# A decoder of two layers on one core: block-diagonal values by DMA, packed transposes and a bank of heads on ScalarE in the first cross attention, and statistics moved into the last phase

## The chip, the cores and the metric

The kernel runs on one core of a Trainium2 chip. The metric is the device time of one execution in microseconds (us). Three runs of the kernel before lie at 2202.43 to 2216.45 us, their median at 2204.71.

## The reference, cut to what matters

x is 64 x 128 x 128 in fp32 (batch, position, channel), the context 64 x 77 x 128, with a mask of valid context positions per batch. Six sublayers follow one another, each added to x and layer-normed without weights: x = layernorm(x + sublayer(x)). They are an attention over the batch axis (softmax of negative squared distances), a masked cross attention, a gated feed-forward part with a mixture of experts, a linear attention, a second cross attention, and a block that routes 63 of the 128 positions of each batch through a small transformer layer. The second sublayer, on which most of the change bears, has 16 heads of 8 channels:

```
v, k, q = context @ Wv.T, context @ Wk.T, x @ Wq.T     per head, 8 x 8 weights
energy = where(mask == 0, -1e20, q . k)                 128 x 77 per batch and head
attention = softmax(energy / sqrt(128), over the 77)
x = layernorm(x + (attention @ v) @ Wo.T + bo)
```

## The kernel before

The kernel is a chain of phases with a barrier between them, each with its own semaphores and one instruction list for each engine. `load` (L93) brings the first weights; `phase_a` (L169) is the first attention, 64 pairs of positions, one a step; `phase_b` (L454) the first cross attention, 64 batches, one a step; `phase_c`, `phase_d` and `phase_e` the three next sublayers; `phase_f` (L1774) the routed block, in four parts of 16 batches that go in two pairs. Then `norm_rows` (L114) computes the constants of the last norm for all 64 batches, and `store_normed` (L2284) normalises x on VectorE and ScalarE (half each) and stores it in eight pieces. x stays in SBUF between the phases.

In phase A all of x is loaded twice, transposed (`xT`) and not (`xa`), in three slices each that SP issues one behind the other; the first four steps use the first slice, and before the steady loop PE waits for all of them (`landed`, 64). Behind them SP issues the weights and the raw context (`CTX`, 2.46 MB) that later phases use.

Phase B is a software pipeline over the batches. `Steps` (L63) runs one body per step n on every engine, and each helper takes the batch that is due there, up to four ahead of n or four behind. What orders the work is the order written into each engine's body, and semaphores between the engines. In step n:

- PE (L610): `scores(n)` (four mask matmuls L580, four score matmuls L583, into four PSUM banks of four heads each, `ps_s`), once VectorE has taken the scores of n-1 away (`sub_sb`); transposes of the probabilities `turn_p(n-3)` 0 and 1 (L593, four heads each, 128 x 77); `attend(n-4)` (L602, 16 matmuls); on even n `keys(n+4)` (L565), which waits for the context load of two batches; `turn(n+3)` (L572), the transpose of a normed x; `turn_p` 2; `output(n-4)` (L608); `turn_p` 3. `turn(n+3)` waits for `rows_in(n+2)`, and for odd n also for `copy_keys(n+3)`.
- ScalarE (L668): `exps(n-1)` L655 over all 16 heads; `rows_in(n+2)` L645; on odd n `copy_keys(n+3)` L650; `copy_p(n-3)` 0 and 1 (L661, the transposes out of PSUM); `entry(n+4)` L639 (the norm of x); `outputs(n-4)` L666; `copy_p` 2 and 3.
- VectorE (L723): `sums(n-2)` L701 and a reciprocal; `centre(n)`: the maximum over the keys (L709) and the subtract from PSUM to `p` (L712); `residual(n-4)` with its statistics.
- GpSimd: `keys(n+2)` (keys spread to four heads), `normalize(n-2)` (L533), `values(n-3)` (the context copied to the padded block form `vpad`), `bias(n+4)`.
- SP (L500): on even n `context(n+4)` (L498), which waits only until PE has read the buffer (`k_ps`); it therefore runs ahead.

At the start of phase B VectorE multiplies three weights with a block mask, PE forms two products of weights, and GpSimd clears `vpad` and `pT`.

In the code, `done(eng, sem, n)` waits until `sem` has counted the work of step n:

```python
def done(eng, sem, n, per=1):
...
    eng.wait_ge(sem, n * per + per)
```

## Time and profile before

| what | us |
| --- | --- |
| median of three runs | 2204.71 |
| the profiled execution, its own time | 2210.97 |
| its span, first to last instruction | 2209.2 |
| steady stretch of phase B, 38 steps | 200.0 |

The profile is of one execution. Engines: PE is TensorE's matmuls, PEld its weight loads, DVE VectorE, ACT ScalarE, POOL GpSimd, SP SyncE, which issues the DMAs here. An arrow in front of a releaser (`<-DVE b_p L712`) names what ended the engine's idle time, and L712 is line 712 of the kernel. Tiles carry the prefix of their phase (`a_`, `b_`, ..., `mod_` for phase F). The granted clock is given as a share of 2.4 GHz.

### The profile page before, as it was taken

The numbers are of one execution on the slowest core, as the hardware profiler recorded it, in microseconds if no ns is written. First come the engines' busy times: TensorE is split into PE (matmuls) and PEld (weight loads), VectorE is DVE, ScalarE is ACT, GpSimd is POOL, SyncE is SP. The second block draws the span as 40 slices with busy tenths as digits, with TensorE's granted clock in tenths as the row PEclk, the third lists the DMA queues.
The fourth block names the chain that finished last, engine by engine and source line by source line (L and its number), as shares of the span: only waits on it lengthen the run. The fifth ranks groups of instructions, "written<-read, shape, count | busy, mean of one in ns | idle before, by whom it ended". The sixth has DMA issues, their size and how long they took to land. (4 is left out here: it accounts for less than half of the span.)

```text
span 2209.2 us, 52958 instructions
## 1 busy us (share of the span) xinstructions
PE 1993.0 (90%) x18311; PEld 1415.6 (64%) x18311; DVE 1449.3 (66%) x3022; ACT 1138.7 (52%) x2060; POOL 771.8 (35%) x737
## 2 busy tenths in 40 slices
PE   6999959999989999999997999989999999994673
PEld 6999837676654444444444774448888888883452
DVE  3777769999964555455445973446777777774665
ACT  3666648888863333333334643335556655653223
POOL 1111146666632333333333430014444444441020
PEclk7999969999988999999999989999999999995766
DMA  7212220000004211111110006753222222221002
GB/s 276 39 20 37 48 66 8 9 7 7 6 1 149 89 74 42 77 77 61 54 77 1 0 2 264 306 198 95 81 81 83 80 83 82 83 60 49 1 1 76
DMA packets 124775, 157.29 MB, mean 71 GB/s; under 512 B 6605, under 2 KB 112077, under 8 KB 114637
## 3 DMA queue, kind: packets, MB, share of 16 engines
q1 hardware_dynamic: 124124, 155.73, 21.7%
q8 instruction: 43, 0.70, 0.1%
q10 hardware_dynamic: 576, 0.59, 0.1%
q14 instruction: 32, 0.25, 0.0%
HBM read 107.26 MB, written 49.05 MB: 71 GB/s over the span
## 5 line engine op out<-in xcount | busy, mean ns | idle before, releaser
L1476 POOL TENSOR_TENSOR e_pn<-e_p,e_rc 128x1232 f32<-128x1232 f32 x64 | 219.4, 3428 | 177.5 <-DVE e_rc L1709 177.5
L840 POOL TENSOR_TENSOR c_gu<-c_tb,c_sg 128x512 f32<-128x512 f32 x128 | 161.9, 1265 | 331.0 <-PE c_ps_y L885 166.5
L974 ACT ACTIVATE c_sg<-c_ps_a 128x512 f32<-128x512 f32 x160 | 95.6, 597 | 239.0 <-PE c_ps_b L870 238.9
L1561 PE MATMUL e_ps<-e_vo,EW 128*128 128x128 f32 x1280 | 175.3, 277 | 2.9 <-ACT EW L1629 2.9
L661 ACT ACTIVATE b_pT<-b_ps_t 77x512 f32<-77x512 f32 x256 | 145.0, 591 | 60.8 <-PE b_ps_t L593 56.0
L1530 PE MATMUL e_ps<-cT,e_g 128*128 (+1 forms) x1024 | 166.8, 296 | 5.2 <-ACT EW L1616 5.2
L869 PE MATMUL c_ps_a<-c_h,w_c_w 128*128 128x512 f32 x320 | 166.7, 603 | 0.0
L870 PE MATMUL c_ps_b<-c_h,w_c_w 128*128 128x512 f32 x320 | 164.3, 595 | 0.0
L885 PE MATMUL c_ps_y<-c_gu,w_c_w 128*128 128x512 f32 x320 | 163.3, 592 | 0.5 <-POOL c_gu L840 0.5
L1629 ACT ACTIVATE EW<-e_ps 128x512 f32<-128x512 f32 (+1 forms) x192 | 99.9, 523 | 123.6 <-PE e_ps L1550 123.6
L1561 PEld LDWEIGHTS e_ps<-e_vo,EW 128*128 128x128 f32 x1280 | 160.3, 193 | 3.8 <-issue 3.8
L1517 PE MATMUL e_ps<-EW,e_xT 128*128 128x308 f32 x512 | 147.9, 429 | 12.4 <-ACT EW L1616 12.4
L1048 DVE TENSOR_TENSOR c_tb<-c_ps_b,c_cb 128x512 f32<-128x512 f32 x128 | 88.1, 688 | 95.1 <-PE c_ps_b L870 95.0
L593 PE MATMUL b_ps_t<-identity,b_p 128*77 128x128 f32 x1024 | 149.1, 279 | 0.8 <-ACT b_pT L661 0.7
L533 POOL TENSOR_TENSOR b_p<-b_p,b_rc 128x1232 f32<-128x1232 f32 x64 | 143.9, 2249 | 10.0 <-DVE b_rc L704 9.3
L1530 PEld LDWEIGHTS e_ps<-cT,e_g 128*128 128x128 f32 x1024 | 141.9, 191 | 8.1 <-ACT EW L1616 7.9
L1616 ACT ACTIVATE EW<-e_ps 128x462 f32<-128x462 f32 (+1 forms) x192 | 98.2, 511 | 86.6 <-PE e_ps L1530 86.6
L1706 DVE TENSOR_REDUCE e_rs<-e_p 128x16 f32<-128x1232 f32 x64 | 91.9, 1436 | 77.2 <-ACT e_p L1622 77.2
L593 PEld LDWEIGHTS b_ps_t<-identity,b_p 128*77 128x77 f32 x1024 | 119.2, 150 | 29.0 <-issue 26.4
L1507 PE MATMUL e_ps<-e_wvo,cT 128*128 128x512 f32 (+1 forms) x312 | 135.9, 598 | 0.9 <-DVE e_g L1673 0.9
L1517 PEld LDWEIGHTS e_ps<-EW,e_xT 128*128 128x128 f32 x512 | 91.3, 188 | 47.0 <-ACT EW L1616 12.9
L870 PEld LDWEIGHTS c_ps_b<-c_h,w_c_w 128*128 128x128 f32 x320 | 61.1, 191 | 77.1 <-issue 77.1
(382 smaller groups left out, 4379.8 us busy)
## 6 DMA issues: line engine op xcount, KB each, us to landing
e_vo<-vo_dram SPq DMA_DIRECT2D x64, 640.0 KB, 4.5
vo_dram<-e_vb SPq DMA_DIRECT2D x38, 1024.0 KB, 3.9
c_cb<-cb_dram SPq DMA_DIRECT2D x32, 1024.0 KB, 5.6
out_dram<-X SPq DMA_DIRECT2D x8, 512.0 KB, 4.5
sums_dram<-a_xa SPq DMA_DIRECT2D x14, 256.0 KB, 3.6
X<-sums_dram SPq DMA_DIRECT2D x7, 512.0 KB
CTX<-ctx_dram SPq DMA_DIRECT2D x1, 2464.0 KB
b_ct<-ctxT_dram SPq DMA_DIRECT2D x32, 77.0 KB, 1.9
```

What stands on the lines that cost most here:

```text
L533: nc.gpsimd.tensor_tensor(p[:, s], p[:, s], rc[:, s % 2].unsqueeze(2).to_broadcast([S, H, SC]), ALU.mult).then_inc(pn_sb, 1)
L593: last = nc.tensor.transpose(ps_t[:, j % 2, S * g:S * g + S], p[:, s, 4 * g + j, :], st.ident[:])
L661: nc.scalar.activation(pT[0:SC, s % 2, j].rearrange("p g q -> p (g q)"), ps_t[:, j % 2, :], ACT.Copy).then_inc(t_sb, 1)
L840: nc.gpsimd.tensor_tensor(gu[:, i % GR, :], tb[:, i % 2, :], sg[:, q, :], ALU.mult).then_inc(gp_sb, 1)
L869: nc.tensor.matmul(ps_a[:, bank, :], w1, rhs, start=True, stop=True)
L870: nc.tensor.matmul(ps_b[:, bank, :], w2, rhs, start=True, stop=True).then_inc(sem, 1)
L885: nc.tensor.matmul(ps_y[:, s, :], st.w["c_w2"][:, SEQ[i], :], gu[:, i % GR, :], start=i == 0, stop=i == U - 1).then_inc(y_ps, 1)
L1476: nc.gpsimd.tensor_tensor(pn[:, s % 2, 0:SC, :], p[:, s % 2].rearrange("p h k -> p k h"), rc[:, s % 2].unsqueeze(1).to_broadcast([S, SC, H ...
L1507: nc.tensor.matmul(ps[0:rows(m), 4 * (m % 2) + j, :], st.cT[:, VC * m:VC * m + rows(m)], wvo[:, 512 * j:512 * j + 512], start=True, stop=T ...
L1517: last = nc.tensor.matmul(ps_s[:, i, 0:4 * SC], xT[:, s, :], kk[:, s // 2, 4 * i:4 * i + 4, s % 2, :], start=True, stop=True)
L1530: last = nc.tensor.matmul(ps_k[:, (h - a) * 2 * SC:(h - a + 1) * 2 * SC], g[:, 8 * (s % 2) + h, :], pair, start=True, stop=True)
L1561: last = nc.tensor.matmul(ps_y[:, 0:D], pT[:, s % 2, j, :], vo[:, s, j, :], start=j == 0, stop=j == PC - 1)
```

## The change

Phase B. The probabilities of a batch lie as one row of 1,232 columns, padded to ten blocks of 128, and are turned by ten transposes of 128 x 128 instead of 16 of 128 x 77; a block holds parts of two or three heads. The matching block-diagonal values (128 x 320 floats per batch, 160 KB) are laid out on the host and come by a DMA for each step, `values(n)`, which stands at the head of SP's step. `attend` has ten matmuls, `output` three, `copy_p` three calls instead of four. For the last four heads (`VH` = 12) ScalarE takes the exponential itself out of PSUM, with the negative maximum as a bias and the sum as a second result (`exps_bank`); VectorE scales that maximum, and subtracts and sums for twelve heads only. `scores(n)` also waits for the bank's exponentials of n-1. The order of ScalarE's step changes. Block-diagonal weights come from the host, so the products and memsets at the start go.

Phase A. The first two columns of `xT` come in `load`; the others are issued in need's order with a semaphore each, and the later weights behind the tenth step. The raw context isn't loaded any more.

Phase F. Statistics, constants and normalisation of parts 0 and 1 (32 batches) are put between the work of the second pair, the statistics on VectorE, the normalisation on ScalarE; parts 2 and 3 follow at the end, half on each engine. x is stored in pieces of 16 or 8 batches as they are done, in phase F; `norm_rows` for this norm and `store_normed` go.

```diff
                 sp.dma_start(st.X[rows], sums[rows]).then_inc(back_in, 16)
 
-            for part, sem in ((slice(0, FIRST), first_in), (slice(FIRST, N // 2), landed), (slice(N // 2, N), landed)):
-                sp.dma_start(xT[:, part, :], dram["xT"][:, part, :]).then_inc(sem, 16)
-                sp.dma_start(xa[:, part, :], dram["x"][:, part, :]).then_inc(sem, 16)
+            sp.dma_start(xT[:, 2:FIRST, :], dram["xT"][:, 2:FIRST, :]).then_inc(first_in, 16)
+            sp.dma_start(xa[:, 0:FIRST, :], dram["x"][:, 0:FIRST, :]).then_inc(xa_first, 16)
+            sp.dma_start(xT[:, FIRST:N, :], dram["xT"][:, FIRST:N, :]).then_inc(landed, 16)
...
+                if isinstance(n, int) and n == 0:
+                    pe.wait_ge(first_in, 16)
                 if isinstance(n, int) and n == plan.first - 1:
-                    pe.wait_ge(landed, 64)
+                    pe.wait_ge(landed, 16)
...
+    PB, HK = 10, H * SC
+    TG = ((0, 4), (4, 8), (8, 10))
+    VH = 12
...
+            def values(n, s):
+                done(sp, o_ps, n - 4, 4)
+                src = dram["ctxb"][bass.ds(n * 128, 128), :] if not isinstance(n, int) else dram["ctxb"][128 * n:128 * n + 128, :]
+                sp.dma_start(vb[:, s, :], src).then_inc(vb_in[s], 16)
+
             def step(n, s):
+                if plan.has(n):
+                    values(n, s)
                 if s % 2 == 0 and plan.has(n + 4):
                     if isinstance(n, int) and n == -4:
...
+                done(pe, e3_sb, n - 1)
...
+                a, b = TG[c]
+                for j in range(a, b):
+                    last = nc.tensor.transpose(ps_t[:, (3 * s + c) % 2, S * (j - a):S * (j - a) + S], p[:, s, 128 * j:128 * j + 128],
+                                               st.ident[:])
                 last.then_inc(t_ps, 1)
...
             def attend(n, s):
-                done(pe, v_sb, n)
+                pe.wait_ge(vb_in[s], 4 * n + (16 - 4 * s))
...
+                pe.wait_ge(t_sb, n * 3 + 3)
+                for c in range(PB):
+                    last = nc.tensor.matmul(ps_o[32 * (c % 4):32 * (c % 4) + 32, S * (c // 4):S * (c // 4) + S],
+                                            vb[:, s, 32 * c:32 * c + 32], pT[:, s % 2, c, :], start=True, stop=True)
+                    if c >= PB - 4:
+                        last.then_inc(o_ps, 1)
...
             def output(n, s):
                 done(pe, oT_sb, n)
-                nc.tensor.matmul(ps_o[:, 256:256 + D], oT[:, s % 2, :], wvo[:], start=True, stop=True).then_inc(y_ps, 1)
+                for g in range(3):
+                    rows = 128 if g < 2 else 64
+                    last = nc.tensor.matmul(ps_o[:, 384:384 + D], oT[0:rows, s % 2, g, :], wvo[0:rows, g, :], start=g == 0, stop=g == 2)
+                last.then_inc(y_ps, 1)
...
-                if plan.has(n - 3):
-                    turn_p(n - 3, (s - 3) % 4, 3)
...
+            def exps_bank(n, s):
+                done(act, nm_sb, n)
+                done(act, rc_sb, n - 2)
+                done(act, t_ps, n - 4, 3)
+                for j in range(H - VH):
+                    h = VH + j
+                    last = nc.scalar.activation(p[:, s, SC * h:SC * h + SC], ps_s[:, 3, SC * j:SC * j + SC], ACT.Exp, scale=scale,
+                                                bias=nm[:, s % 2, j:j + 1], accum_out=rs[:, s % 2, h:h + 1])
+                last.then_inc(e3_sb, 1)
...
             def step(n, s):
+                if plan.has(n - 3):
+                    copy_p(n - 3, (s - 3) % 4, 0)
                 if plan.has(n - 1):
                     exps(n - 1, (s - 1) % 4)
+                if plan.has(n - 3):
+                    copy_p(n - 3, (s - 3) % 4, 1)
                 if plan.has(n + 2):
                     rows_in(n + 2, (s + 2) % 4)
                 if s % 2 == 1 and plan.has(n + 3):
                     copy_keys(n + 3, (s + 3) % 4)
                 if plan.has(n - 3):
-                    copy_p(n - 3, (s - 3) % 4, 0)
-                    copy_p(n - 3, (s - 3) % 4, 1)
+                    copy_p(n - 3, (s - 3) % 4, 2)
+                if plan.has(n - 4):
+                    outputs(n - 4, s)
+                if plan.has(n):
+                    exps_bank(n, s)
                 if plan.has(n + 4):
                     entry(n + 4, s)
-                if plan.has(n - 4):
-                    outputs(n - 4, s)
-                if plan.has(n - 3):
-                    copy_p(n - 3, (s - 3) % 4, 2)
-                    copy_p(n - 3, (s - 3) % 4, 3)
...
-                nc.vector.tensor_reduce(rs[:, s % 2, :], p[:, s], AX.X, ALU.add).then_inc(rs_sb, 1)
+                nc.vector.tensor_reduce(rs[:, s % 2, 0:VH], p[:, s, 0:VH * SC].rearrange("p (h k) -> p h k", k=SC), AX.X,
+                                        ALU.add).then_inc(rs_sb, 1)
                 done(dve, rs_sb, n)
+                done(dve, e3_sb, n)
...
-                done(dve, t_ps, n - 4, 4)
-                nc.vector.tensor_tensor(p[:, s].rearrange("p (a h) k -> p a h k", a=4), sc,
-                                        mx[:, s % 2].rearrange("p (a h) -> p a h", a=4).unsqueeze(3).to_broadcast([S, 4, 4, SC]),
+                done(dve, e3_sb, n - 2)
+                nc.vector.tensor_scalar(nm[:, s % 2], mx[:, s % 2, VH:H], -scale, None, ALU.mult).then_inc(nm_sb, 1)
+                done(dve, t_ps, n - 4, 3)
+                nc.vector.tensor_tensor(p[:, s, 0:VH * SC].rearrange("p (a h k) -> p a h k", a=3, k=SC), sc[:, 0:3],
+                                        mx[:, s % 2, 0:VH].rearrange("p (a h) -> p a h", a=3).unsqueeze(3).to_broadcast([S, 3, 4, SC]),
                                         ALU.subtract).then_inc(sub_sb, 1)
...
+            dst = out.rearrange("b s d -> s b d")
+            for p in range(PARTS):
+                a, m = OB * p, OB * p + (OB // 2 if p >= 2 else 0)
+                if m > a:
+                    sp.wait_ge(by_dve, OB // 2 * (p - 1))
+                    sp.dma_start(dst[:, a:m, :], st.X[:, a:m, :]).then_inc(gone, 16)
+                sp.wait_ge(by_act, sum(OB // 2 if q >= 2 else OB for q in range(p + 1)))
+                sp.dma_start(dst[:, m:a + OB, :], st.X[:, m:a + OB, :]).then_inc(gone, 16)
+            sp.wait_ge(gone, 16 * (PARTS + 2))
...
+                if pair[0] == 2:
+                    spread(0)
+                    constants(0)
...
+                if pair[0] == 2:
+                    shift(0)
+                    spread(1)
+                    constants(1)
...
+                if pair[0] == 2:
+                    shift(1)
...
-                    for i in range(NB * PG):
-                        vec.bn_stats(st.STATS[:, b + i, :], st.X[:, b + i, :]).then_inc(st_sb, 1)
-            dve.wait_ge(st_sb, B)
+                    if p >= 2:
+                        spread(p)
+                        constants(p)
+            for p in (2, 3):
+                shift(p)
+                for b in range(OB * p, OB * p + OB // 2):
+                    vec.tensor_scalar(st.X[:, b, :], st.X[:, b, :], st.MEAN[:, b:b + 1], st.RSTD[:, b:b + 1],
+                                      ALU.subtract, ALU.mult).then_inc(by_dve, 1)
...
+                if pair[0] == 2:
+                    root(1)
+                    normal(0, 0, 8)
...
+            normal(1, 8, 16)
+            root(2)
+            root(3)
+            normal(2, 8, 16)
+            normal(3, 8, 16)
...
-                st.CTX = early.enter_context(nc.sbuf_tensor("CTX", [SC, B, D], F32))
-                second.append((st.CTX[:], dram["ctx"]))
-                load(nc, first)
-                phase_a(nc, st, dram, second + later)
+                with ExitStack() as only_a:
+                    st.XT = only_a.enter_context(nc.sbuf_tensor("XT", [D, S // 2, 128], F32))
+                    load(nc, [(st.XT[:, 0:2, :], dram["xT"][:, 0:2, :])] + first)
+                    phase_a(nc, st, dram, second + later)
...
-        phase_f(nc, st, dram)
-        norm_rows(nc, st, "norm_out")
-        store_normed(nc, st, out)
```

## Rows read from the trace of the kernel before

**Rows 1.** Windows: stretch, us, busy PE, PEld, DVE, ACT, POOL, clock, DMA share, GB/s.

```profile
320.00:634.00 314.00, 299.75 (x3845) 219.55 (x3844) 292.58 (x362) 255.48 (x505) 211.47 (x237) 1.00 0.03 7
```

**Rows 2.** Groups by form, 400 to 600 us: count, busy us, mean ns, idle us before.

```profile
L661 ACT ACTIVATE b_pT<-b_ps_t 77x512 f32<-77x512 f32 x153 | 86.6, 591 | 37.1 <-PE b_ps_t L593 34.5
...
L712 DVE TENSOR_TENSOR b_p<-b_ps_s,b_mx 128x1232 f32<-128x1232 f32 x38 | 54.8, 1442 | 5.3
L709 DVE TENSOR_REDUCE b_mx<-b_ps_s 128x16 f32<-128x1232 f32 x39 | 54.2, 1389 | 0.0
L701 DVE TENSOR_REDUCE b_rs<-b_p 128x16 f32<-128x1232 f32 x38 | 54.1, 1424 | 1.0
L655 ACT ACTIVATE b_p<-b_p 128x1232 f32<-128x1232 f32 x38 | 46.3, 1217 | 0.0
L639 ACT ACTIVATE b_xs<-X,SHIFT,RSTD 128x128 f32 x38 | 18.5, 486 | 0.0
L666 ACT ACTIVATE b_oT<-b_ps_o 128x128 f32<-128x128 f32 x38 | 10.6, 278 | 0.6
L650 ACT ACTIVATE b_kp<-b_ps_x 128x154 f32<-128x154 f32 x19 | 5.5, 291 | 0.0
```

**Rows 3.** Timeline of PE, 445 to 449.5 us: start, us, instructions, idle before.

```profile
445.00 0.72 PE L580 MATMUL b_ps_s<-b_mb,b_identb 128*128 x4 [0.25 <-DVE b_p L712]
...
446.38 1.10 PE L593 MATMUL b_ps_t<-identity,b_p 128*77 128x128 f32 x8
447.41 1.08 PE L602 MATMUL b_ps_o<-b_pT,b_vpad 128*32 128x128 f32 x32
448.42 0.53 PE L565 MATMUL b_ps_x<-b_ct,b_gt 128*128 128x154 f32 x2
448.78 0.27 PE L572 MATMUL b_ps_x<-identity,b_xs 128*128 128x128 f32 x1
448.89 0.60 PE L593 MATMUL b_ps_t<-identity,b_p 128*77 128x128 f32 x4
```

**Rows 4.** Timeline of ACT at 447 us.

```profile
447.25 1.08 ACT L661 ACTIVATE b_pT<-b_ps_t 77x512 f32<-77x512 f32 x2 [0.59 <-PE b_ps_t L593]
```

**Rows 5.** DMA issues of L498: one in the timeline, durations in ns, to landing.

```profile
449.13 11.10 SPq L498 DMA_DIRECT2D b_ct<-ctxT_dram  x2
...
L498 SPq DMA_DIRECT2D b_ct<-ctxT_dram x32: 327/335/428, 286.6 to 586.0; - x32
...
DMA to landing us min/median/max: 1.8/1.9/3.4
```

**Rows 6.** Groups by form, whole run: prices on ScalarE.

```profile
L974 ACT ACTIVATE c_sg<-c_ps_a 128x512 f32<-128x512 f32 x160 | 95.6, 597 | 239.0 <-PE c_ps_b L870 238.9
...
L975 ACT ACTIVATE c_sg<-c_ps_a,c_bf 128x512 f32<-128x512 f32 x32 | 22.0, 688 | 50.5 <-PE c_ps_b L870 50.5
...
L2102 ACT ACTIVATE mod_std<-mod_var 128x2 f32<-128x2 f32 x4 | 0.8, 203 | 2.5 <-DVE mod_var L1961 2.5
```

**Rows 7.** Windows (as rows 1) of the end of phase F and of the tail.

```profile
2100.00:2187.00 87.00, 58.92 (x428) 43.89 (x428) 52.85 (x118) 19.60 (x43) 12.71 (x4) 0.70 0.00 1
2187.00:2209.20 22.20, 0.00 (x0) 0.00 (x0) 10.53 (x42) 13.88 (x34) 0.00 (x0) 0.50 0.66 189
```

**Rows 8.** Window (as rows 1) of the start of phase B.

```profile
287.00:320.00 33.00, 19.42 (x80) 10.85 (x81) 22.52 (x24) 11.85 (x26) 16.05 (x17) 0.50 0.29 92
```

**Rows 9.** Timeline of PE: the eight transposes at the lower clock.

```profile
316.94 1.99 PE L593 MATMUL b_ps_t<-identity,b_p 128*77 128x128 f32 x8
```

**Rows 10.** Timeline of ACT in phase A: one Exp of each of three steps.

```profile
28.07 1.02 ACT L270 ACTIVATE a_p<-a_ps_s 128x1024 f32<-128x1024 f32 x1 [3.16 <-PE a_ps_s L316]
...
54.32 1.02 ACT L270 ACTIVATE a_p<-a_ps_s 128x1024 f32<-128x1024 f32 x1
...
73.52 1.02 ACT L270 ACTIVATE a_p<-a_ps_s 128x1024 f32<-128x1024 f32 x1
```

**Rows 11.** Timeline of PE: the first matmul of phase B.

```profile
291.22 0.80 PE L556 MATMUL b_ps_x<-b_bdq,b_bdk 128*128 128x128 f32 x2 [11.21 <-DVE b_identb L691]
```

More of the change, by code:

```diff
@@ L1847, in phase_f @@
         x2 = f.sb("x2", [R, 2, PG, D])
+        OB = NB * PG
+        zd, zv, zw, zs = (f.sb(n, [S, 2, OB]) for n in ("zd", "zv", "zw", "zs"))
+        (zc_sb, zv_sb, zs_sb, zr_sb, by_dve, by_act, gone) = f.sems("zc_sb", "zv_sb", "zs_sb", "zr_sb", "by_dve", "by_act", "gone")
         ps = f.ps("ps", [128, 2, 4, 512])
@@ L1967, in scale_rows, with spread, constants, shift @@
                 vec.tensor_tensor(hn[:, s], src, rs[:, s].unsqueeze(2).to_broadcast([R, PG, D]), ALU.mult).then_inc(sem, 1)
+            def spread(p):
+                dve.wait_ge(r_sb, p + 1)
+                for b in range(OB * p, OB * p + OB):
+                    vec.bn_stats(st.STATS[:, b, :], st.X[:, b, :]).then_inc(st_sb, 1)
+            def constants(p):
+                dve.wait_ge(st_sb, OB * (p + 1))
+                done(dve, zs_sb, p - 2)
+                t, own = p % 2, slice(OB * p, OB * p + OB)
+                row_variance(dve, vec, zc_sb, lambda k: 8 * p + k, zv_sb, st.STATS[:, own, :], st.MEAN[:, own],
+                             zd[:, t], zv[:, t], zw[:, t])
+            def shift(p):
+                own = slice(OB * p, OB * p + OB)
+                dve.wait_ge(zs_sb, p + 1)
+                vec.reciprocal(st.RSTD[:, own], zs[:, p % 2]).then_inc(zr_sb, 1)
+                dve.wait_ge(zr_sb, 2 * p + 1)
+                vec.scalar_tensor_tensor(out=st.SHIFT[:, own], in0=st.MEAN[:, own], scalar=-1.0, in1=st.RSTD[:, own],
+                                         op0=ALU.mult, op1=ALU.mult).then_inc(zr_sb, 1)
             for pair in pairs:
@@ L2092, in _, with root, normal @@
                 copy(MT[:, 4 * half:4 * half + 4].rearrange("p g r -> p (g r)"), ps[:, 1, half, :]).then_inc(mt_sb, 1)
+            def root(p):
+                done(act, zv_sb, p, 4)
+                done(act, zr_sb, p - 2, 2)
+                nc.scalar.activation(zs[:, p % 2], zv[:, p % 2], ACT.Sqrt).then_inc(zs_sb, 1)
+            def normal(p, a, b):
+                act.wait_ge(zr_sb, 2 * p + 2)
+                for b in range(OB * p + a, OB * p + b):
+                    nc.scalar.activation(st.X[:, b, :], st.X[:, b, :], ACT.Identity, scale=st.RSTD[:, b:b + 1],
+                                         bias=st.SHIFT[:, b:b + 1]).then_inc(by_act, 1)
             for pair in pairs:
@@ L2133, in _ @@
                     copy(oT[:, s].rearrange("p g r -> p (g r)"), ps[:, s, 3, 0:PG * R]).then_inc(oT_sb, 1)
+                if pair[0] == 2:
+                    normal(1, 0, 8)
                 for p in pair:
@@ L2281, in _ @@
                     last.then_inc(sc_ps, 1)
-def store_normed(nc, st, out):
-    with ExitStack() as ctx:
-        f = Frame(nc, ctx, "store")
-        PARTS = 8
-        step = B // PARTS
-        (low, high, gone) = f.sems("low", "high", "gone")
-        block = f.block()
-        dst = out.rearrange("b s d -> s b d")
-        @block.vector
-        def _(dve):
-            for i in range(PARTS):
-                for b in range(step * i, step * i + step // 2):
-                    nc.vector.tensor_scalar(st.X[:, b, :], st.X[:, b, :], st.MEAN[:, b:b + 1], st.RSTD[:, b:b + 1],
-                                            ALU.subtract, ALU.mult).then_inc(low, 1)
-        @block.scalar
-        def _(act):
-            for i in range(PARTS):
-                for b in range(step * i + step // 2, step * i + step):
-                    nc.scalar.activation(st.X[:, b, :], st.X[:, b, :], ACT.Identity, scale=st.RSTD[:, b:b + 1],
-                                         bias=st.SHIFT[:, b:b + 1]).then_inc(high, 1)
-        @block.sync
-        def _(sp):
-            for i in range(PARTS):
-                sp.wait_ge(low, step // 2 * (i + 1))
-                sp.wait_ge(high, step // 2 * (i + 1))
-                sp.dma_start(dst[:, step * i:step * i + step, :], st.X[:, step * i:step * i + step, :]).then_inc(gone, 16)
-            sp.wait_ge(gone, 16 * PARTS)
 def rows(a):
@@ L2356, in layouts @@
     out["a_outb"] = a["L0_attn_out_b"].reshape(1, D)
-    for name in ("Wq", "Wk", "Wv"):
-        out["b_" + name.lower()] = np.tile(a["L0_xattn_" + name], (H, H))
+    for name in ("Wq", "Wk"):
+        own = out["b_" + name.lower()] = np.zeros((D, D), np.float32)
+        for h in range(H):
+            own[HD * h:HD * h + HD, HD * h:HD * h + HD] = a["L0_xattn_" + name]
+    wv3 = np.zeros((D, 3, 4, 4, HD), np.float32)
+    ctxb = np.zeros((B, 128, 10, 4, HD), np.float32)
+    context = a["ctx_1024"].reshape(B, SC, H, HD)
+    for c in range(10):
+        first = 128 * c // SC
+        for h in range(first, min(H, -(-128 * (c + 1) // SC))):
+            wv3[HD * h:HD * h + HD, c // 4, c % 4, h - first] = a["L0_xattn_Wv"]
+            lo, hi = max(SC * h, 128 * c), min(SC * h + SC, 128 * c + 128)
+            ctxb[:, lo - 128 * c:hi - 128 * c, c, h - first] = context[:, lo - SC * h:hi - SC * h, h]
+    out["b_wv"], out["ctxb"] = wv3.reshape(D, 3, D), ctxb.reshape(B * 128, 10 * 32)
     out["b_woT"], out["b_bo"] = rows(a["L0_xattn_Wo"].T), a["L0_xattn_bo"].reshape(1, D)
```

119 lines of the change are left out of this document (58 added, 61 removed).

## The prediction

> **What bounds the kernel now.** I read the busy shares by stage first, then the groups of instructions of the first cross attention (phase B), then its engines' timelines. In the steady stretch of phase B [rows 1] TensorE is busy 299.75 of 314 us, VectorE 292.58, ScalarE 255.48, with the granted clock at 1.00. Busy PE is not PE at its peak, so I go on to the groups [rows 2]: 38 steps in 200 us, a period of 5.26 us, and per step three VectorE instructions of 1.42, 1.39 and 1.44 us with almost no idle time ahead of them (0.0 to 5.3 us in 200). VectorE bounds the phase. The timelines say how the others fit in: PE waits .25 us for VectorE's subtract before the scores [rows 3], ScalarE only for PE's transposes [rows 4]. So every engine runs some steps ahead of what it hands over, and the longest list of work (VectorE's) sets the period. The context load is seen nowhere as a wait: SP issues it about four steps early, with .335 us for an issue and 1.9 us to its landing [rows 5].
>
> **The change in phase B, part by part.** Lists of work first. VectorE loses a quarter of the sums and of the subtract (.36 each) and gains a small tensor_scalar (some .2, the small operation of [rows 6]): at most 4.74 us. PE drops 6 of 16 transposes and 6 of 16 attend matmuls, and gains two in output, which lie beside the bank. POOL loses `values`. By lists alone the phase would get faster. But two new waits close loops through several engines, and a loop's period is the sum along it.
>
> *First loop.* `scores(n+1)` now waits on PE for `e3_sb(n)`: four Exp of `exps_bank(n)` on ScalarE that read the last bank of `ps_s`. In ScalarE's order these stand behind `copy_p(n-3)` 0, 1 and 2 and `outputs(n-4)`, and copy 2 needs PE's last transposes of step n, which need `turn(n+3)`, which needs `rows_in(n+2)` of the same step. So nothing of step n+1 can start before ScalarE has gone through step n up to its bank, and ScalarE can't begin before PE has done scores(n) and the first transposes. Before, VectorE's subtract released the scores, without a wait on that step's transposes. Queued behind the waiting scores on PE are all transposes, and ScalarE waits for those.
>
> I add it up from the start of scores(n). ScalarE instructions overlap by .10 (two copies of .59 end after 1.08 [rows 4]), so each counts its duration less .10, and the hand-over from ScalarE to PE counts nothing, which favours the change. Durations that no row has go by the slope of .83 ns a column (512 against 128 columns, .597 and .278 [rows 2, 6]).
> - scores 1.38 (445.00 to 446.38), four transposes .64 with their release: 2.02 [rows 3].
> - copy 0 .49, exps of 924 columns .86 (1.217 less 308 columns at .83 ns, less .10), copy 1 .49, rows_in .18 (128 columns, as L666), on odd steps copy_keys in full, .29: 4.33 [rows 2].
> - turn .11, two transposes .42 (448.78 and 448.89 are the starts of turn and transposes): 4.86 [rows 3].
> - copy 2 of 256 columns .28, outputs .28 and .18: 5.60.
> - the bank. A copy of 77 columns would be .278 less 51 x .83 ns, .236; a bias by pointer adds .091 (688 against 597 ns [rows 6]): .327. The accumulated sum has no row. Low end: it costs nothing, .227 from start to start, .91 for four. High end: a second small instruction for each, priced as the nearest ScalarE row (.278 [rows 2]), .605, 2.42 for four. In between lies .327 with most of the .203 of the smallest ScalarE instruction [rows 6]: .475 each, **1.9**, which I take.
>
> An odd step comes to 7.5 us.
>
> *Second loop, even steps.* SP's step now begins with `values(n)`, which waits for attend(n-4), and that is in PE's step n. `context(n+4)` stands behind it, and PE waits for its data in keys(n+4) of the same step n, right behind attend(n-4). Before, it had been issued four steps ahead; now the transfer lies open in every even step, with turn, the last transposes, ScalarE's copy 2, outputs and bank queued behind. Attend ends at 2.41 + .70 = 3.11 (the first eight transposes end at 2.41; 16 attend matmuls, 32 instructions in the trace, take 1.08 [rows 3], so ten take .68). Then SP: .18 from PE's keys end (448.95) to its next issue at 449.13, two issues at .335 with .08 between, of which .42 before the second: 3.71. Landing 1.9: 5.61, a little later behind the 160 KB of `vb`: I take 5.7 (the longest landing of [rows 5], 3.4, would make it 7.1). keys .36: 6.06; turn, transposes, copy 2, outputs as above (.11, .42, .28, .46): 7.33; the bank 1.9: **9.2** us.
>
> Of 60 steps between filling and draining 28 are even with a load (n = 4 to 58), 30 odd, 2 even without (7.3): 28 x 9.2 + 30 x 7.5 + 2 x 7.3 = 497 us against 60 x 5.26 = 316: **+182**. The bank's ends make it -60 and +31.
>
> *The clock.* In the new loops PE waits in every step, twice for 1 to 2.5 us. The trace's row with bursts and waits of that kind is the end of phase F: PE 58.92 of 87 us busy, granted clock .70 [rows 7], that is 60% of the time at the lower level of 1.2 GHz instead of 2.4; at the start of phase B, behind a long wait, the clock is .50 throughout [rows 8]. At the low level eight transposes take 1.99 us [rows 9] against 1.10 [rows 3], factor 1.8. On the path PE has 3.8 us in an even step and 2.1 in an odd one, so the whole phase at low clock would cost 28 x 3.0 + 32 x 1.7 = 138 us (.8 of the path's share each time); at 60% **+83**. Both ends, 0 and 138, are rivals below.
>
> **The other parts.** *Phase A:* the first loads are shorter, and attention starts before all of x is there. Now four steps of the Exp take 26.25 us (28.07 to 54.32) and the next five 19.20, 3.84 each [rows 10]: 10.9 us lost. I take **-9** (0 if the split loads share the bandwidth and end as late, -13 with something off the start); the weights that now wait for ten steps are needed in phase B only. *Start of phase B:* no products on VectorE and no memsets; PE waits 11.21 us before its first matmul at 291.22 [rows 11], most of it for loads and statistics that stay: **-3.5** (0 to -4.5). *Phase F:* behind the last work of PE 22.2 us remain, in which VectorE works 10.53 and ScalarE 13.88 [rows 7], 24.4 together for norm and its statistics over all 64 batches. Half of the batches go earlier; 12.2 over two engines is 6, with statistics and the last store about 13 us. The moved statistics stand on VectorE ahead of the scaling for the second pair and can cost at most half of VectorE's 10.53 there, 5.3; VectorE is idle 34 of the 87 us [rows 7], so most is hidden: **-8** (-14 to +5). Dropping the 2.46 MB of raw context is inside phase A's term.
>
> **Sum.** The profiled execution took 2211.0 us (span 2209.2 and 1.8 around it): 2211.0 + 182 + 83 - 9 - 3.5 - 8 = 2455. The median of the runs, 2204.7, lies 6.3 lower, so I forecast **2450 us**, slower by 11%.
>
> **The rivals.**
> 1. *The clock stays high in phase B.* For: before, it was 1.00 there [rows 1], with waits in every step too, if short ones. Against: the .70 of [rows 7]. 2450 - 83: **2366**.
> 2. *Every burst of PE starts at the low level.* For: each even step has a DMA wait in it, and after the long wait at the start of phase B the clock is .50 [rows 8]. Against: in [rows 7] 40% of the time stayed high. 2450 + 55: **2504**. The Trainium skill, "TensorE: Matmul & The Clock Gate", section "HAM oscillation — how this bites in real kernels", tells of a matmul loop whose waits for a load throw TensorE back each time, so that every burst starts at the low level; by that rule this rival holds, and the .50 of [rows 8] agrees with it while the .70 of [rows 7] agrees only in part.
> 3. *The context load isn't late* (SP reaches it early enough, or keys has slack that I don't see). Then the 28 even steps come to 7.7 (keys behind rows_in, .36 more than 7.3), -43 in all; PE's exposed work is then that of an odd step, 60 x 1.7 x .6 = 61 instead of 83, -22: **2385**. Against: the wait for attend(n-4) and the keys stand in the same step.
> 4. *The other side: lists decide, faster.* One mechanism, at one place: if `exps_bank(n)` ended so early in ScalarE's step that scores(n+1) found it done, the loops would be open and the longest list, ScalarE's with some 5.1 us (the terms of the odd step without PE's, and entry's .49 [rows 2]), would rule: phase B -10, with the other terms -20: **2174**. It decides where the path of copy 2, outputs and bank behind PE's last transposes falls below the 5.26 of before; by the rows it is 7.5, and even with the bank at .91 it is 6.5. So little speaks for it.
>
> **Chances.** Forecast .44, rival 1 .20, rival 2 .14, rival 3 .15, rival 4 .07. Of rival 4's .07, .05 are faster by over 1% (it is 1.4% on its middle), .02 within 1%, which is about what a measurement of this kernel can tell from no change; all others are slower: .93. The range: from below rival 1 with half of the bank's low end (2366 - 30) to above rival 2 with most of its high end (2504 + 26): 2335 to 2530.
>
> **What would show it.** Right: phase B's steps alternate near 7.5 and 9.2 us; on even steps PE waits for the DMA of `b_ct` ahead of keys, and the scores wait for ScalarE's `b_p`; VectorE's share in phase B falls to 55 to 65%; the granted clock there falls below 1; the tail behind the last hT scaling is 9 us shorter. Wrong: a period near 5, VectorE still without idle time, or a `b_ct` that lands before PE comes to the keys; an Exp of the bank far from .475 us would mis-size the first loop, a clock near 1.00 the third term.

## The result, and the profile after

The changed kernel takes 2489.45 us (median of four runs, 2489.39 to 2493.84) against 2206.69 for the kernel before in the same comparison: a ratio of 1.128, 95% interval 1.124 to 1.131, slower by 283 us. The forecast was 2450 us, with a range of 2335 to 2530.

Where the time went shows in the first and last weight load of the mask matmuls, one group of them for each step of phase B (count, durations in ns, first and last start in us). First the kernel before, then the changed one:

```profile
L580 PEld LDWEIGHTS b_ps_s<-b_mb,b_identb x256: 95/97/152, 297.1 to 628.3; 128*128 128x128 bf16 x128
```

```profile
L591 PEld LDWEIGHTS b_ps_s<-b_mb,b_identb x256: 95/118/152, 283.4 to 908.6; 128*128 128x128 bf16 x128
```

The first scores come 13.7 us earlier, and from the first step's group to the last one's it is 625.2 us instead of 331.2: +294.0. Phase F, from the attention matmuls of its first pair (at 2061.4 and 2348.3) to the end of the span (2209.2 and 2487.3), takes 139.0 us instead of 147.8: -8.8. Another 6.6 us were added between phase B and there; their cause stays open (among the profiles of nine of the runs below, the same stretch varies by over 9 us). Together +278.1, the difference of the spans.

The busy time of phase B's middle, in the columns of [rows 1]:

```profile
320.00:634.00 314.00, 232.43 (x1514) 148.90 (x1518) 175.30 (x213) 140.17 (x507) 101.28 (x91) 0.68 0.07 20
```

No engine is full any more: VectorE falls from 292.58 to 175.30 of 314 us, ScalarE from 255.48 to 140.17, and the granted clock from 1.00 to .68. Work that is this far from filling any engine is waiting somewhere, in turn. PE's timeline over one even step (the view starts among its first eight transposes), one odd step (from 509.36) and the next even one (from 518.21) shows where:

```profile
499.65 1.27 PE L605 MATMUL b_ps_t<-identity,b_p 128*128 128x128 f32 x5
500.85 1.27 PE L614 MATMUL b_ps_o<-b_pT,b_vb 128*32 128x128 f32 x20
505.13 0.81 PE L575 MATMUL b_ps_x<-b_ct,b_gt 128*128 128x154 f32 x2 [3.00 <-DMA b_ct<-ctxT_dram]
505.73 0.42 PE L582 MATMUL b_ps_x<-identity,b_xs 128*128 128x128 f32 x1
505.95 0.64 PE L605 MATMUL b_ps_t<-identity,b_p 128*128 128x128 f32 x2
507.48 1.95 PE L623 MATMUL b_ps_o<-b_wvo,b_oT 128*128 128x128 f32 x6 [0.90 <-ACT b_oT L693]
509.36 1.21 PE L591 MATMUL b_ps_s<-b_mb,b_identb 128*128 x4
...
511.84 1.97 PE L605 MATMUL b_ps_t<-identity,b_p 128*128 128x128 f32 x8
513.74 1.50 PE L614 MATMUL b_ps_o<-b_pT,b_vb 128*32 128x128 f32 x20
...
516.81 1.13 PE L623 MATMUL b_ps_o<-b_wvo,b_oT 128*128 128x128 f32 x6 [0.90 <-ACT b_oT L693]
518.21 0.70 PE L591 MATMUL b_ps_s<-b_mb,b_identb 128*128 x4 [0.28 <-ACT b_p L677]
...
519.57 1.09 PE L605 MATMUL b_ps_t<-identity,b_p 128*128 128x128 f32 x8
...
524.30 0.50 PE L575 MATMUL b_ps_x<-b_ct,b_gt 128*128 128x154 f32 x2 [2.86 <-DMA b_ct<-ctxT_dram]
...
526.03 1.94 PE L623 MATMUL b_ps_o<-b_wvo,b_oT 128*128 128x128 f32 x6 [0.90 <-ACT b_oT L693]
```

Read it line by line. After attend PE stands for 3.00 us until the context load lands. Then keys, turn, the last two transposes, and again .90 until ScalarE has copied them and the output of attend out of PSUM. The output's three matmuls come last, and behind them the next scores, without a wait in the even step and with .28 for the bank (`b_p`, L677) in the odd one. The bank's last instruction ends together with the odd step's output (517.94 on PE):

```profile
517.75 0.21 ACT L677 ACTIVATION_READ_ACCUMULATOR b_p<-b_ps_s,b_nm 128x1 f32 x1
```

Between the long wait and the middle of the odd step the same matmuls take up to 1.8 times as long: eight transposes 1.97 us against 1.09 in the next even step, the output 1.95 against 1.13. That is the lower of the two clock levels (granted clock .51 from 505.13 to 509.36, .50 from there to 513.70). It does not begin at the same place in every step: behind the next wait for the load, at 524.30, the keys matmul takes .50 us and not .81, and only the output is slow.

SP's own list shows why the load is late (compare [rows 5]):

```profile
502.34 0.33 SPq L513 DMA_DIRECT2D b_vb<-ctxb_dram  x1
502.87 0.33 SPq L508 DMA_DIRECT2D b_ct<-ctxT_dram  x1
```

Attend ends at 502.12; `values` follows at 502.34 and `context` behind it. Its landing takes 2.0 us in the median, and PE wants it at once.

The groups of the changed kernel, 500 to 700 us (columns as in [rows 2]):

```profile
L741 DVE TENSOR_SCALAR b_nm<-b_mx 128x4 f32<-128x4 f32 x20 | 29.3, 1467 | 0.7
...
L677 ACT ACTIVATE b_p<-b_ps_s,b_nm 128x77 f32<-128x77 f32 x76 | 23.2, 319 | 0.0
...
L677 ACT ACTIVATION_READ_ACCUMULATOR b_p<-b_ps_s,b_nm 128x1 f32 x76 | 15.5, 204 | 0.0
...
L575 PE MATMUL b_ps_x<-b_ct,b_gt 128*128 128x154 f32 x20 | 7.6, 479 | 29.4 <-DMA b_ct<-ctxT_dram 29.4
```

Two prices that had no row before: the Exp with a bias pointer takes .319 us and the read of its sum .204, .30 from start to start together, so the bank of four is 1.2 us. And VectorE's product over four columns takes 1.467 us, of which more below.

### The profile page after: what moved, and what is told of

Same layout as the page of the kernel before. It is cut to its first block and busy times, and to the rows that moved or that the text cites. A ratio compares the mean times of both kernels' runs of the same rounds, so it can differ in the third digit from the quotient of the medians.

```text
span 2487.3 us, 52040 instructions
## 1 busy us (share of the span) xinstructions
PE 2135.0 (86%) x17419; PEld 1474.4 (59%) x17419; DVE 1501.0 (60%) x3093; ACT 1163.1 (47%) x2591; POOL 754.4 (30%) x672
## 5 line engine op out<-in xcount | busy, mean ns | idle before, releaser
L686 ACT ACTIVATE b_pT<-b_ps_t 128x512 f32<-128x512 f32 (+1 forms) x192 | 99.8, 523 | 339.0 <-PE b_ps_t L605 339.0
L750 DVE TENSOR_TENSOR X<-b_ps_o,X 128x128 f32 (+1 forms) x64 | 18.7, 291 | 227.5 <-PE b_ps_o L623 227.5
L623 PE MATMUL b_ps_o<-b_wvo,b_oT 128*128 128x128 f32 (+1 forms) x384 | 97.1, 387 | 58.3 <-ACT b_oT L693 58.3
L605 PE MATMUL b_ps_t<-identity,b_p 128*128 128x128 f32 x640 | 139.0, 371 | 0.1
L605 PEld LDWEIGHTS b_ps_t<-identity,b_p 128*128 128x128 f32 x640 | 106.5, 194 | 49.2 <-issue 47.7
## 6 DMA issues: line engine op xcount, KB each, us to landing
XT<-xT_dram SPq DMA_DIRECT2D x1, 3584.0 KB, 12.5
```

The source lines that it names most:

```text
L605: last = nc.tensor.transpose(ps_t[:, (3 * s + c) % 2, S * (j - a):S * (j - a) + S], p[:, s, 128 * j:128 * j + 128], st.ident[:])
```

## The experiments

All ratios are to the kernel before, run in the same comparison. e1 to e4, e8 and e11 were run twice each, the others four to ten times.

| run | edit on the changed kernel | us | ratio, 95% interval |
| --- | --- | --- | --- |
| changed kernel | none | 2489.45 | 1.128 (1.124 to 1.131) |
| e1 | context load ahead of values | 2369.22 | 1.072 (1.064 to 1.079) |
| e2 | no bank on ScalarE | 2485.76 | 1.125 (1.114 to 1.135) |
| e8 | e1 and e2 | 2370.67 | 1.073 (1.063 to 1.082) |
| e3 | ScalarE's old order | 2355.12 | 1.065 (1.058 to 1.073) |
| e11 | e1, rows_in first on ScalarE | 2290.32 | 1.036 (1.033 to 1.038) |
| e4 | e1 and e3 | 2265.52 | 1.026 (1.023 to 1.029) |
| e10 | e4, small reduce for the small product | 2210.36 | 0.999 (0.997 to 1.000) |
| e7 | e4, negative maximum from the large reduce | 2210.02 | 0.999 (0.998 to 1.001) |
| e6 | e4, no bank | 2209.09 | 0.999 (0.998 to 1.001) |
| e12 | e6, residual one place later | 2206.19 | 0.998 (0.996 to 0.999) |
| e9 | e7, entry behind the bank | 2200.42 | 0.995 (0.993 to 0.997) |
| e5 | the old phase B; phases A and F changed | 2193.25 | 0.993 (0.991 to 0.995) |

**e1: the context load ahead of the values.**

```diff
-                if plan.has(n):
-                    values(n, s)
                 if s % 2 == 0 and plan.has(n + 4):
...
                         context(n + 4, s)
+                if plan.has(n):
+                    values(n, s)
```

> The changed kernel (2489 us; in its phase B odd steps take 8.85 us and even steps with a context load some 11.9) with one edit: SP issues context(n+4) ahead of values(n) instead of behind it. Theory A (the prediction's second loop: the load issued behind the wait for attend lies open in every even step): PE no longer waits for b_ct, an even step costs what an odd one does plus the keys matmul, some 9.3 us, so 30 x 2.6 = 78 us go: 2410 us, and down to 2360 if the granted clock rises with the shorter waits. Rival (the long steps come from ScalarE's order alone, and the load only fills a gap that is there anyway): 2480 to 2490 us.

Measured 2369.22 us, 120 less, between the two figures of theory A. PE's timeline of this run has no wait for the load; keys waits for ScalarE's `rows_in` (L659), and the rest of the step is as in the odd steps:

```profile
446.99 0.50 PE L575 MATMUL b_ps_x<-b_ct,b_gt 128*128 128x154 f32 x2 [1.23 <-ACT b_xT L659]
...
448.72 1.13 PE L623 MATMUL b_ps_o<-b_wvo,b_oT 128*128 128x128 f32 x6 [0.90 <-ACT b_oT L693]
450.12 0.70 PE L591 MATMUL b_ps_s<-b_mb,b_identb 128*128 x4 [0.28 <-ACT b_p L677]
...
457.40 0.72 PE L591 MATMUL b_ps_s<-b_mb,b_identb 128*128 x4 [0.28 <-ACT b_p L677]
```

The odd step from 450.12 to 457.40, at the high clock, is 7.28 us long.

The granted clock of 320 to 634 us rises with it, from .68 to .87:

```profile
320.00:634.00 314.00, 232.79 (x1946) 150.40 (x1944) 217.92 (x272) 177.36 (x636) 129.82 (x117) 0.87 0.09 25
```

So the late load is one cause, and part of its cost is the slower clock. An estimate of the parts: ahead of keys PE waits 2.9 us in the mean in the changed kernel (43.6 us in 15 waits, 320 to 634 us) and .9 in e1 (15.9 in 18), so the wait itself is 28 x 2.0 = 56 of the 120 us, and the other 64 go with PE's slower work.

**e2 and e8: no bank.** VectorE subtracts and sums all 16 heads, ScalarE takes one Exp; the wait of the scores is gone with the bank.

```diff
-    VH = 12
+    VH = 16
...
-                done(pe, e3_sb, n - 1)
...
-                if plan.has(n):
-                    exps_bank(n, s)
```

> The changed kernel without the bank on ScalarE: VectorE subtracts and sums all 16 heads again, ScalarE takes one Exp over 1232 columns, and the scores no longer wait for e3_sb; all else stays. Theory A (the prediction's first loop as it was put: the scores' wait for the bank closes it): the bank's 1.2 us a step go from the path, 60 x 1.2 = 72 us, so 2417 us or less. Rival B (the orders close the loop, not that wait: copy 0 stands first in ScalarE's step, rows_in, copy 2 and outputs behind it, and PE's output matmuls, which need them, stand last in PE's step): PE's output ends as late as the bank did, and the Exp is .26 us longer: 2475 to 2505 us.

> Both edits: context(n+4) ahead of values(n), and no bank on ScalarE. Theory A: both loops are open and VectorE's list of 5.1 to 5.3 us a step decides, 60 x 5.26 = 316 us against 624: some 2185 us. Rival B (the order of ScalarE and PE closes the step without the bank too): within 20 us of the run with the context first alone.

2485.76 and 2370.67 us: with or without the late load, taking the bank away changes nothing that can be measured in this order. The edit is an exchange, though: in e8 the .28 that the scores wait for the bank are gone, but the one Exp between copies 0 and 1 takes 1.22 us instead of .96, and PE waits 1.43 us ahead of turn instead of 1.20. Theory A, which expected 72 us and more, falls all the same. PE's timeline of e2 says what stands in the bank's place:

```profile
508.31 1.16 PE L621 MATMUL b_ps_o<-b_wvo,b_oT 128*128 128x128 f32 x6 [0.90 <-ACT b_oT L681]
509.40 1.21 PE L589 MATMUL b_ps_s<-b_mb,b_identb 128*128 x4
```

The output still waits .90 for ScalarE, and the scores start as soon as it is through. With the bank gone, the step is about as long as before and closed by the two written orders: PE's, with the output last, and ScalarE's, with all that the output needs behind copies 0 and 1.

**e3, e11, e4: ScalarE's order.** e3 and e4 put back the order of before, with the bank between outputs and copy 2 (exps, rows_in, copy_keys, copies 0 and 1, entry, outputs, bank, copy 2; the diff shows its head); e11 moves only rows_in and copy_keys to the head.

```diff
+                if plan.has(n - 1):
+                    exps(n - 1, (s - 1) % 4)
+                if plan.has(n + 2):
+                    rows_in(n + 2, (s + 2) % 4)
+                if s % 2 == 1 and plan.has(n + 3):
+                    copy_keys(n + 3, (s + 3) % 4)
                 if plan.has(n - 3):
                     copy_p(n - 3, (s - 3) % 4, 0)
-                if plan.has(n - 1):
-                    exps(n - 1, (s - 1) % 4)
-                if plan.has(n - 3):
                     copy_p(n - 3, (s - 3) % 4, 1)
...
```

> The changed kernel with ScalarE's old order in phase B: exps, rows_in, copy_keys, copies 0 and 1, entry, outputs, then the bank, then copy 2. SP's order and the bank stay. Theory A (the bank's wait closes the loop) expects the gain of the copies no longer in front of the bank's step but the bank still last: odd steps 6 to 6.5, even steps with the late load 8 to 9, phase B some 450 us, 2310 us. Rival B (order): rows_in no longer waits for copies 0 and 1, so turn and the last transposes of a step follow attend at once; odd steps 5.3 to 6, even ones 7 with the late load: phase B 375 to 420 us, 2240 to 2285 us.

> The changed kernel with context ahead of values (2369 us, odd steps 7.3 us where the clock is high, 9.2 where it is low) and one more edit: ScalarE's rows_in and copy_keys stand at the head of its step, ahead of copy 0; the rest of the order stays (exps between copies 0 and 1, copy 2, outputs, bank). Theory B in detail (rows_in behind the copies is what makes turn, the last transposes, copy 2, outputs and PE's output run one behind the other at the step's end): turn and the last transposes follow attend at once, and the step is 2.02 + .49 + .86 + .49 + .28 + .46 to outputs, 4.6, and to the bank's end 5.8, with hand-over 6.2 where the clock is high: 60 x 1 = 60 us less and some for the clock, 2275 to 2310 us. Rival (the Exp between copies 0 and 1 is what costs; rows_in is only short): 2350 to 2369 us.

> Context(n+4) ahead of values(n), and ScalarE's old order (bank behind outputs, copy 2 last); the bank stays. Theory B (two orders, SP's and ScalarE's, made the whole loss): PE waits neither for the load nor for rows_in behind the copies, and what is left is the longest list or the loop scores, maximum, negative maximum, bank. VectorE's tensor_scalar of 4 columns took 1.47 us in the changed kernel (it ended with GpSimd's normalize), so VectorE's list is 6.0 us: phase B 60 x 6.0 to 6.6 = 360 to 396 us against 624, 2225 to 2261 us. Rival (the bank's wait decides as soon as the others are open, with maximum and tensor_scalar in front of it): 7 us a step, some 2285 us.

e11 gave 2290.32 us, inside what the order's theory expected: moving two short copies to the head of ScalarE's step is worth 79 us. The whole old order (e4) brings another 25, 2265.52, a few us over theory B's upper end. e3, the old order with the load still late, missed both theories' figures at 2355.12: its PE waits 2.90 us for the load and its granted clock is .83 in the middle, where I had priced the steps at the high level.

**e10 and e7: the product over four columns.** In e4 the scores still wait for the bank (1.06 us at 450.35), and the bank for that product. e4's timelines of VectorE, GpSimd and ScalarE:

```profile
447.28 1.45 DVE L740 TENSOR_SCALAR b_nm<-b_mx 128x4 f32<-128x4 f32 x1
```

```profile
446.46 2.25 POOL L549 TENSOR_TENSOR b_p<-b_p,b_rc 128x1232 f32<-128x1232 f32 x1
```

```profile
448.77 0.33 ACT L677 ACTIVATE b_p<-b_ps_s,b_nm 128x77 f32<-128x77 f32 x1 [0.66 <-DVE b_nm L740]
```

The product ends at 448.73, GpSimd's normalize at 448.71. In the changed kernel it is the same: 513.53 + 1.50 and 512.76 + 2.25, 515.03 and 515.01. e10 leaves the place, the columns and the tile as they are and changes the form of the instruction (the scale goes into the copy of the key weights); e7 needs none, as the large reduce writes the negative maximum.

```diff
-                nc.vector.tensor_scalar(nm[:, s % 2], mx[:, s % 2, VH:H], -scale, None, ALU.mult).then_inc(nm_sb, 1)
+                nc.vector.tensor_reduce(nm[:, s % 2], mx[:, s % 2, VH:H].unsqueeze(2), AX.X, ALU.max, negate=True).then_inc(nm_sb, 1)
```

```diff
-                nc.vector.tensor_reduce(mx[:, s % 2], sc, AX.X, ALU.max).then_inc(mx_sb, 1)
+                nc.vector.tensor_reduce(mx[:, s % 2], sc, AX.X, ALU.max, negate=True).then_inc(mx_sb, 1)
```

> The run with context ahead of values and ScalarE's old order (2265 us, 6.19 us a step) with the small tensor_scalar of VectorE (128 x 4 in SBUF, 1.45 us, and it ended when GpSimd's normalize did) replaced by a small tensor_reduce of the same four columns to the same tile at the same place; the scale is folded into the copy of the key weights. Theory (a tensor_scalar from SBUF to SBUF waits until GpSimd's instruction is over, a tensor_reduce doesn't): the instruction takes .1 to .3 us, the step 5.5 to 5.7 us, 2220 to 2235 us. Rival (any instruction of VectorE there waits, for the maximum or for GpSimd): 1.2 to 1.5 us, 6.19 us a step, 2260 to 2270 us.

> Context ahead of values, ScalarE's old order, and the bank kept without the small tensor_scalar: the reduce writes the negative maximum itself, the scale is folded into the copy of the key weights, so bank and subtract take the maximum as it is. Theory: VectorE's list falls to some 4.6 us, ScalarE's is 4.9 to 5.1, and the loop scores, maximum, bank is 1.4 + 1.5 + 1.2 and two hand-overs, 4.6: the step is 5.0 to 5.3 us and the time 2165 to 2190 us, a little below the run without a bank. Rival (what decides in the run with the tensor_scalar isn't that instruction): within 15 us of that run.

The groups of 400 to 600 us, e10 and then e4:

```profile
L740 DVE TENSOR_REDUCE b_nm<-b_mx 128x4 f32<-128x4 f32 x37 | 5.8, 157 | 1.3
```

```profile
L740 DVE TENSOR_SCALAR b_nm<-b_mx 128x4 f32<-128x4 f32 x31 | 45.9, 1480 | 1.1
```

157 ns against 1,480 for the same four columns, and 55 us of the run (2210.36 against 2265.52), more than I had expected. e7, at 2210.02, adds nothing to that. The Trainium skill, "SBUF — State Buffer", section "SBUF: two separate sides", tells of a pair of ports that VectorE and GpSimd share, taken whole for one instruction by a GpSimd operation or by some forms of VectorE's, while the other engine stands still. The trace agrees: the tensor_scalar ends .02 us behind GpSimd's instruction, and the tensor_reduce does not wait.

**e6, e9, e12: what is left.** e6 is e4 without the bank. e9 is e7 with entry moved, since e7's steps run scores, copies, entry, outputs, bank, scores.

```diff
-                if plan.has(n + 4):
-                    entry(n + 4, s)
                 if plan.has(n - 4):
                     outputs(n - 4, s)
...
                     copy_p(n - 3, (s - 3) % 4, 2)
+                if plan.has(n + 4):
+                    entry(n + 4, s)
```

> As the run before, without the bank: packed transposes and values by DMA, context ahead of values, ScalarE's old order, VectorE subtracting and summing all 16 heads. Theory B: nothing of the loss is left; VectorE's list of 5.1 to 5.26 us a step decides as in the kernel before, phase B some 316 us, and with phases A and F as in the change (13.7 and 8.8 us less, 3 us given back in between) 2180 to 2190 us. Rival (the packed transposes and the DMA cost something of their own, three output matmuls on PE, copies of 128 instead of 77 partitions): 2200 us or more.

> The run with the negative maximum from the reduce (2210 us, 5.41 us a step) with ScalarE's entry(n+4) moved behind the bank and copy 2. Theory: what is left there is a loop scores, first transposes, copies 0 and 1, entry, outputs, bank, scores, in which entry takes .38 us from start to start; without it the bank's start is set by VectorE's maximum (1.44 us behind the scores) or by outputs, the step is 5.05 to 5.15 us and the time 60 x .3 = 18 us less: 2190 to 2195 us. Rival (PE's list, 4.9 us odd and 5.1 even with hand-overs, is the bound already): 2203 to 2210 us.

e6 missed: 2209.09 us where 2180 to 2190 were expected, its rival's side. e7 missed in the same way. e9 took 10 us off, about half of what was expected, and ended between its theory's figures and its rival's: its step is 5.35 us (e7's 5.46, both means of the last 59), and the scores still wait for the bank:

```profile
444.49 0.70 PE L590 MATMUL b_ps_s<-b_mb,b_identb 128*128 x4 [0.32 <-ACT b_p L676]
```

In e6 the waits of 400 to 600 us (total, times, longest) show VectorE waiting for PE's output, which its counterpart with the old phase B does not:

```profile
DVE X L732 <- PE b_ps_o L621: 5.7, 18, 0.3
```

e12 was to take that wait away:

```diff
                 if plan.has(n - 2):
                     sums(n - 2, (s - 2) % 4)
                 if plan.has(n):
                     centre(n, s)
-                if plan.has(n - 4):
-                    residual(n - 4, s)
```

with `residual(n - 5)` ahead of the sums in place of it.

> The run without a bank, with context ahead of values and ScalarE's old order (2209 us, 5.46 us a step where the old phase B takes 5.26), with VectorE's residual of a batch one step later, at the head of its step instead of at the end. Theory (what is left of the loss is VectorE waiting .33 us at the end of every other step for PE's output, which now has three matmuls of 1.13 us instead of one of .39): VectorE has no wait left, its list of 5.1 to 5.25 us decides, 60 x .2 to .3 = 12 to 18 us less: 2191 to 2198 us. Rival (the wait moves to the subtract and the scores: the loop scores, maximum, subtract, Exp and copies is as long as the step): 2205 to 2212 us.

It can't tell the two apart, and that was to be seen beforehand: the end of one step and the head of the next are the same place in a list that repeats, and in the trace the residual still waits .34 us for the output. So 2206.19 us says nothing more than e6's 2209.09. Why the new phase B takes 5.43 us a step in e6 and 5.35 in e9 where the old one takes 5.22 (means of the last 59) stays open; the three output matmuls (1.13 us instead of .39) are the nearest suspect, and no run isolates them.

**e5: the old phase B.** Phase B, the raw context and their weights as before; phases A and F as changed.

> The changed kernel with the phase B of before (raw context loaded again, among the later weights): phases A and F alone are changed. By the two profiles the way to the first scores is 13.7 us shorter and the end 8.8 us; of the 3.6 us between, the memsets and products at the start of phase B come back. Expected 2207 - 10 - 9 = 2188 us (2178 to 2196). Rival (phase A's gain came from dropping the 2.46 MB of raw context): 2198 us.

2193.25 us, inside the expected 2178 to 2196: .7% faster than the kernel before, and the fastest version here (e9's interval overlaps with it). PE's timeline of its first scores:

```profile
287.24 1.23 PE L586 MATMUL b_ps_s<-b_mb,b_identb 128*128 128x308 bf16 x4
```

Before, they started at 297.24. The 10.0 us come although the raw context is loaded, so phase A's gain is not that of dropping it; the other 3.7 of the changed kernel's 13.7 belong to the start of phase B.

## Why the prediction was right, and where a step missed

*The second loop: right in place and order, its price too small.* From the scores' start at 518.21, the next even step, where the clock is high at first, reaches its keys matmul at 524.30, 6.1 us behind; worked out were 5.7. What the load costs in all was put at 65 us (rival 3: 43 for the steps and 22 for the clock); e1 takes it out and 120 us with it. By the estimate above the wait is 56 of them, so the term that was much too small is the clock's: rival 3 left the share of the low level at 60%, and in e1 it falls to 26% (.87).

*The first loop: a real loop, closed by something else.* That step n+1 can't start before ScalarE has gone through step n was right, and the step that the sum follows (rows_in, turn, last transposes, copy 2, outputs) is the measured one: 7.3 us odd steps in e1 where the clock is high, against 7.5. The step that failed is "`scores(n+1)` now waits on PE for `e3_sb(n)`" as the cause: e2 and e8 remove the wait, at the price of a longer Exp, and the time stays. What closes the loop is ScalarE's new order with PE's output at its end, as e11 and e4 show. The output was put "beside the bank" at no cost. At the high clock the two end together (the bank at 517.96, the output at 517.94); at the lower level the output, with 1.95 us, ends last (509.43 against 508.63), and taking one away leaves the other.

*The bank: mis-sized.* 1.9 us were taken, 1.2 to 1.3 measured (455.84 to 457.15 in e1). That the odd step came so near is partly luck: the hand-over from the bank to PE, put at nothing, takes .25 us (457.15 to 457.40), and the path up to the bank .12 more than its sum (5.72 and 5.60).

*The clock: right in its share.* .68 in the middle of phase B is 64% at the lower level; 60% were taken. That the share of phase F fits here is partly luck: in e1, where PE's longest wait is 1.4 us (320 to 634 us), the clock is .87. The measured time is nearer to the rival of an all-low clock (2504) than to the forecast (2450), but not by that rival's rule: the rows at 513.74 and 516.81 show the clock rising within the odd step. The 29 us by which phase B is longer than forecast lie in the steps themselves, 8.8 and 11.9 us (medians) against the 8.5 and 11.0 that 60% would make of the sum. The Trainium skill, "TensorE: Matmul & The Clock Gate", section "HAM oscillation — how this bites in real kernels", tells of a loop in which every burst behind a wait for a load starts at the low level. The trace agrees only in part: behind the wait that ends at 505.13 the burst starts low (.81 us for keys), behind the one that ends at 524.30 it starts high (.50). Shorter waits are not safe either, as the .87 of e1 shows.

*VectorE's list: wrong, and without a price here.* "At most 4.74 us" took .2 for the small product, from a row of ScalarE; it is 1.47, and the list is 1.44 + 1.47 + 1.11 + 1.10 for its large parts and .83 for the rest, 5.95 us, longer than before. So the faster rival could not have come true even with the loops open; e4, with 6.2 to 6.4 us a step (medians of odd and even ones), is that case. The trace of before had a warning: a tensor_scalar on even fewer columns, with its shortest, median and longest duration in ns.

```profile
L1961 DVE TENSOR_SCALAR mod_var<-mod_ms x8: 169/930/1695, 2024.0 to 2158.2; 128x2 f32<-128x2 f32 x8
```

Timelines of VectorE and GpSimd give the reason for the spread. One of the long ones and GpSimd's instruction beside it:

```profile
2023.97 1.69 DVE L1961 TENSOR_SCALAR mod_var<-mod_ms 128x2 f32<-128x2 f32 x1
```

```profile
2022.03 3.61 POOL L1890 TENSOR_TENSOR X<-X,mod_keep 128x2048 f32<-128x2048 f32 x1 [40.30 <-PE mod_ps L2183]
```

They end at 2025.66 and 2025.64. All four long ones (1.69 to 1.70 us) end within .03 us of a GpSimd instruction; the four that take .17 have none beside them. I took the size of the operation for its price and did not look for its spread.

*Phases A and F: right.* -13.7 us to the first scores (-12.5 forecast), by e5 -10.0 from phase A (-9) and the rest from the start of phase B (-3.5): the Exp of [rows 10] starts 2.65 us earlier in its third step, and the next four steps take 18.80 instead of 26.25:

```profile
25.42 1.02 ACT L275 ACTIVATE a_p<-a_ps_s 128x1024 f32<-128x1024 f32 x1 [3.22 <-PE a_ps_s L320]
...
44.22 1.02 ACT L275 ACTIVATE a_p<-a_ps_s 128x1024 f32<-128x1024 f32 x1
```

Phase F gave 8.8 (8 forecast). From the end of the last statistics, 23.6 us remained before and 13.9 now; VectorE's rows, before and after:

```profile
2182.40 3.19 DVE L2079 BATCH_NORM_STATS2 STATS<-X 128x6 f32<-128x128 f32 x16
```

```profile
2470.19 3.19 DVE L2015 BATCH_NORM_STATS2 STATS<-X 128x6 f32<-128x128 f32 x16
```

Of the 296 us between the changed kernel and e5, the runs in a row give 120 to the place of the load, 104 to ScalarE's order (e1 to e4), 55 to the form of one small instruction (e4 to e10) and 17 to what stays open. The split hangs on the order of the runs: with ScalarE's order changed first it is 134 for that order (e3) and 90 for the place of the load (e3 to e4). (All are medians of comparisons in which the kernel before lay between 2206.7 and 2212.9.)

## What to carry to other kernels

When engines hand work to each other within a step, add up the path through their written orders before the lists of work: a short copy or an issue behind the wrong neighbour can cost more than the work that an edit removes. Put a load whose wait is short ahead of one whose wait is long in the same queue. And when a wait looks like the one that closes a loop, ask what would be last if it were gone.

## What the runs showed of the hardware

A tensor_scalar of 128 x 4 on VectorE took 1.47 us and ended with a GpSimd instruction of 2.25 us; a tensor_reduce of the same columns took .157 at the same place. In the kernel before, a tensor_scalar of 128 x 2 took .17 us four times and 1.69 to 1.70, up to the end of a GpSimd instruction, four times. The sum that an Exp gives beside its result is an instruction of its own, .204 us and .10 of them hidden.
